# Normalised values of the feed-forward input transposed by DMA for seven of eight tiles, with query maxima and the second weight set moved ahead

## The chip, the cores and the metric

The kernel runs on the 8 cores of one Trainium2 chip. Every core runs the same program on its own rows; no core waits for another. The time is that of the slowest core, in device microseconds. The engines are written as in the profile: PE is TensorE (PEld its weight load), DVE is VectorE, ACT is ScalarE, POOL is GpSimd and SP is SyncE, which here only issues DMAs.

## The reference

One pre-norm transformer layer on x of 4 x 2048 x 2048:

```
x = x + attention(layernorm(x))     # 16 query heads in 4 groups, head size 128, rotary
x = x + ffn(layernorm(x))           # hidden size 5632

def attention(x):                   # per group g, head h
    q, k, v = x @ w_aq, x @ w_ak, x @ w_av
    p = softmax(causal(rope(q) @ rope(k).T / sqrt(128)))
    return sum over g, h of (p @ v) @ w_ao
def ffn(x):                         # weights: (int - 128) * scale of the row
    return linear(silu(linear(x, gate)) * linear(x, up), down)
```

Each sequence has 2048 positions, which are 16 tiles of 128 rows.

## The kernel before

A core handles half of one sequence: every second tile of 128 rows is its own (`OWN` = 8), and it computes keys and values of all 16 tiles. The order of work on each engine is written out by hand; engines meet at semaphores, and each engine does its own list strictly in order. The stages, one after the other, are:

1. Normalise and transpose all 16 tiles, then keys, values and the first queries (`stage_a`).
2. Attention: 16 heads of 12 units (`unit(U)`, `u` is the unit within the head). A unit is one pair of score products (L422), one exponential on ACT (L676), a mask or a sum of two halves on DVE (`mask_or_sum`, L880 or L886) and, two units later, the products with V and with ones (`weighted`, L444, L452, L455). Between them PE makes the next head's queries (L393) into bank 7, and at u = 9 and 10 the sums of their squares, also in bank 7 (`norms_q`, L407). DVE takes the maximum of each (`max_q`, L849) at u = 10 and 11. The second `norms_q` writes the bank that the first `max_q` reads, so it waits for it (`qmax_done`). DVE's rotation of the next queries is cut in parts (`part_q`, L788 to L798) spread over the units.
3. Output projection (`project(k, p)`, L490): per own tile k four groups of 16 matmuls. DVE adds the residual (L958, `r_done`) into `rt[k % 2]` and takes statistics, ACT normalises into `x2n[k % 2]` (L706, `x2n_done`). PE transposes `x2n` of tile k-1 (16 transposes of 128x128, L505) between groups 1 and 2 of tile k, and ACT copies the result from PSUM to `x2T` (L710, `t2_ev`). The last tile is transposed after the first product of stage 4. From tile 5 on, DVE forms sums and differences of `x2T` for stage 4 (`x_sums(j)`, L942 to L948), which need tiles j and j+4. SP loads the residual input (`xo`, L255) and stores `rt` to memory (`r_buf`, L258), one of each per tile.
4. Gate and up: 44 sets of weights (`NSET`), each used in 7 products of 8 matmuls (`product(q, k)`, L536; a seven-product scheme for 2x2 blocks) in the order `PLACE = (2, 5, 1, 4, 3, 7, 6)`. A set is loaded by POOL's queue (L318), offset by ACT (`dequantize`, L696, two halves), and completed by DVE with five derived pieces (`weight_piece`, L929). PE waits for all five pieces before a set's first product.
5. Down projection (L573), scale, residual and output.

POOL's queue may load set 1 and 2 only when the last projection group is done (`ao_mm` at 32).

Of the kernel before, what the change touches and what calls it, by code (L numbers as in the profile page):

```python
# [28 lines left out]
NQ = 2 * HEADS  # L29
# [4 lines left out]
def sems(nc, *names):  # L34
    return [nc.alloc_semaphore(n) for n in names]
# [64 lines left out]
def build():  # L100
    nc = bass.Bass("TRN2", target_bir_lowering=False)
# [88 lines left out]
    def bankb(b):  # L190
# [36 lines left out]
    def sync(y):  # L227
        def x_load(t):
            i, _, held = x_place(t)
            if held is not None:  # L230
                y.wait_ge(xln_done, held + 1)
            y.dma_start(xst[i].ap(), dx[t * 128:(t + 1) * 128, :]).then_inc(x_in[i], 16)

        x_load(0)
        y.dma_start(ident.ap(), dident).then_inc(const_in, 16)
        y.dma_start(ones.ap(), dones).then_inc(const_in, 16)
        y.dma_start(mask.ap(), dmask).then_inc(const_in, 16)
        x_load(1)
        x_load(2)
        x_load(3)  # L240
        y.dma_start(cosT[0].ap(), dcos[:, 0:1024]).then_inc(tab_in, 16)
        y.dma_start(sinT[0].ap(), dsin[:, 0:1024]).then_inc(tab_in, 16)
        for t in range(4, NT):
            x_load(t)
            if t == 7:
                y.dma_start(cosT[1].ap(), dcos[:, 1024:2048]).then_inc(tab2_in, 16)
                y.dma_start(sinT[1].ap(), dsin[:, 1024:2048]).then_inc(tab2_in, 16)
                y.dma_start(sgt.ap(), dsg).then_inc(sc_in, 16)
                y.dma_start(sut.ap(), dsu).then_inc(sc_in, 16)
        y.wait_ge(pvz_mm, NU)  # L250
        y.wait_ge(q_mm, NQ)
        for k in range(OWN):
            if k >= 2:
                y.wait_ge(r_done, 4 * (k - 1))
            y.dma_start(xo[k % 2].ap(), dx[k * 128:(k + 1) * 128, :]).then_inc(xo_in[k % 2], 16)  # L255
            if k >= 1:
                y.wait_ge(r_done, 4 * k)
                y.dma_start(drbuf[(k - 1) * 128:k * 128, :],  # L258
                            rt[(k - 1) % 2].ap()).then_inc(r_out[(k - 1) % 2], 16)
        y.wait_ge(r_done, 4 * OWN)  # L260
        y.dma_start(drbuf[(OWN - 1) * 128:OWN * 128, :],
                    rt[(OWN - 1) % 2].ap()).then_inc(r_out[(OWN - 1) % 2], 16)
        y.wait_ge(r_out[0], 16 * OWN // 2)
        y.wait_ge(r_out[1], 16 * OWN // 2)
        y.wait_ge(m_mm[6], NSET)
        y.dma_start(sdb.ap(), bass.AP(dsd.tensor, 0, [[0, 128], [1, M]])).then_inc(sd_in, 16)
        for t in range(OWN):
            y.dma_start(rsl[t].ap(), drbuf[t * 128:(t + 1) * 128, 0:512]).then_inc(rs_in[t], 16)
        for n in range(4 * OWN):
            mc4, t = n // OWN, n % OWN  # L270
            y.wait_ge(out_done, n + 1)
            y.dma_start(dout[t * 128:(t + 1) * 128, mc4 * 512:(mc4 + 1) * 512],
                        ost[t].ap()).then_inc(o_out[t], 16)
            if mc4 < 3:
                y.dma_start(rsl[t].ap(), drbuf[t * 128:(t + 1) * 128, (mc4 + 1) * 512:
                                               (mc4 + 2) * 512]).then_inc(rs_in[t], 16)
        for t in range(OWN):
            y.wait_ge(o_out[t], 16 * 4)
# [52 lines left out]
    def tensor(e):  # L331
# [131 lines left out]
        for U in range(NU + 2):  # L463
# [4 lines left out]
            h, u = U // NH, U % NH  # L468
# [25 lines left out]

        def transpose_x2(k):
            e.wait_ge(x2n_done, k + 1)
            if k == 0:
                e.wait_ge(lnz_done, NQ)
                e.wait_ge(qmax_done, NQ)
            for i in range(2):  # L500
                if k:
                    e.wait_ge(t2_ev, 2 * k - 1 + i)
                for c in range(8):
                    mc = 8 * i + c
                    mm = e.transpose(bankb(6 + i)[:, c * 128:(c + 1) * 128],  # L505
                                     x2n[k % 2].ap()[:, mc * 128:(mc + 1) * 128], ident.ap())
                mm.then_inc(t2_mm, 1)

        for k in range(OWN):
            project(k, 0)  # L510
            project(k, 1)
            if k:
                transpose_x2(k - 1)
            project(k, 2)
            project(k, 3)

# [35 lines left out]
        e.wait_ge(xs_done, 20)  # L552
        for k in (3, 7, 6):
            product(0, k)
        for q in range(1, NSET):
            e.wait_ge(ws_done, 5 * (q + 1))
            for k in PLACE:
                product(q, k)
# [37 lines left out]
    def scalar(s):  # L596
# [101 lines left out]
        for k in range(OWN):  # L698
            if k == 4:
                dequantize(0, 0)  # L700
                dequantize(0, 1)
            scale_and_offset(k, bn2_step, rs2_step)
            if k >= 2:
                s.wait_ge(t2_mm, 2 * (k - 1))
            r = rst.ap()[:, (k % 3) * 4:(k % 3) * 4 + 4]
            s.activation(x2n[k % 2].ap(), rt[k % 2].ap(), AF.Identity, bias=r[:, 2:3],  # L706
                         scale=r[:, 1:2]).then_inc(x2n_done, 1)
            for i in range(2):
                s.wait_ge(t2_mm, 2 * k + i + 1)
                s.copy(bass.AP(x2T, 8 * i * 1024 + k * 128,  # L710
                               [[MCN * 1024, 128], [1024, 8], [1, 128]]),
                       bankb(6 + i)).then_inc(t2_ev, 1)
# [21 lines left out]
        for q in range(NSET):  # L734
            keep(q, 2, 0, f_done, s2_done)
            keep(q, 5, 1, h_done, s5_done)
            if q % 2 == 0:
                if q == 0:
                    s.wait_ge(r_out[1], 16 * OWN // 2)
                s.wait_ge(c21_done, q + 1)  # L740
                silu(q // 2, 0, 1)
                s.wait_ge(c12_done, q + 1)
                silu(q // 2, 1, 0)
            if q == 0:
                dequantize(1, 0)
                dequantize(1, 1)
            if q + 2 < NSET:
                dequantize(q + 2, 0)
                dequantize(q + 2, 1)
            if q % 2 == 0:  # L750
                s.wait_ge(c11_done, q + 1)
                silu(q // 2, 2, 0)
                s.wait_ge(c22_done, q + 1)
                silu(q // 2, 3, 1)

    def vector(v):
# [137 lines left out]

        for U in range(NU + 2):
            h, u = U // NH, U % NH
            if h + 1 < HEADS and u in (10, 11):
                max_q(2 * h + 2 + (u == 11))
            if U < NU:
                mask_or_sum(U)  # L900
            if U >= 2 and (U - 2) % NH in (3, 11):
                evict_o(2 * ((U - 2) // NH) + ((U - 2) % NH == 11))
            if h + 1 < HEADS:
                a, b = 2 * h + 2, 2 * h + 3
                if u == 4:
                    part_q(0, a)
                    part_q(1, a)
                elif u == 5:
                    part_q(2, a)
                elif u == 6:  # L910
                    part_q(3, a)
                elif u == 8:
                    part_q(0, b)
                elif u == 11:
                    part_q(1, b)
                    bias_q(h + 1)
            if u < 2 and 1 <= h < HEADS:
                part_q(2 + u, 2 * h + 1)
# [13 lines left out]
        def x_sums(j):  # L932
# [5 lines left out]
            def new(t):  # L938
                return bass.AP(t, 128 * j, [[8 * 512, 128], [512, 8], [1, 128]])

            v.wait_ge(t2_ev, 2 * (j + 5))
            v.tensor_tensor(new(xs1), part(0, 0), part(1, 1), ALU.add).then_inc(xs_done, 1)  # L942
            v.tensor_tensor(new(xs7), part(1, 0), part(1, 1), ALU.add).then_inc(xs_done, 1)
            v.wait_ge(xs_done, 5 * j + 2)
# [59 lines left out]
        for q in range(NSET):  # L1004
# [15 lines left out]
            v.wait_ge(m_mm[3], q + 1)  # L1020
            v.wait_ge(e_done, q + 1)
            v.tensor_tensor(cs[1].ap(), cs[1].ap(), m[3], ALU.add).then_inc(c12_done, 1)
            v.wait_ge(c21_done, q + 1)
            free_sum(q, 2)
            v.tensor_tensor(cs[2].ap(), cs[0].ap(), t, ALU.add).then_inc(f_done, 1)
            v.wait_ge(c12_done, q + 1)
            free_sum(q, 3)
            v.tensor_tensor(cs[3].ap(), cs[1].ap(), t, ALU.add).then_inc(h_done, 1)
            if up:
                gated(q, 0, c21_done, 1)  # L1030
                gated(q, 1, c12_done, 0)
# [6 lines left out]
            if up:  # L1038
                gated(q, 2, c11_done, 0)
                gated(q, 3, c22_done, 1)  # L1040
            if q == 0:
                next_set(0)

        v.wait_ge(sd_in, 16)
        for mc4 in range(4):
# [108 lines left out]
```

## Time and profile before

| | |
|---|---|
| median of 3 runs | 1471.24 us (1469.56 to 1471.36) |
| the profiled execution, its own time | 1471.4 us |
| its span on the slowest core (core 2) | 1469.6 us |
| spans of the 8 cores | 1465.3 to 1469.6 us, granted clock 0.990 to 0.993 |
| PE busy | 1384.6 us, 94% |
| DVE busy | 848.4 us, 58% |
| ACT busy | 633.9 us, 43% |
| chain that ended last | PE 88%, DMA 4%, ACT 3%, DVE 2%, issue 2% |

The span is from the first to the last instruction of the slowest core; 1.8 us of the execution's time lie outside it. A start in a timeline is in us from the span's start. PE's matmuls overlap: a matmul of 512 columns is shown with 0.38 us, while the next starts about 0.22 us after it, so for PE the starts tell the pace.

### The profile page before, as it was taken

How to read it: one execution, taken by the hardware profiler on the slowest of the kernel's cores; microseconds unless marked ns; L12 is line 12 of the kernel's file. 1: busy time of each engine (PE TensorE's matmuls, PEld its weight loads, DVE VectorE, ACT ScalarE, POOL GpSimd, SP SyncE). 2: the span in 40 equal slices, each digit the busy share in tenths (PEclk: the TensorE clock that was granted, in tenths of full speed). 3: DMA queues.
4: the chain of work that ended last, by engine and by line, in shares of the span. 5: the costliest groups of instructions: out<-in, count | busy, mean ns of one | idle time of the engine just before them, and what ended most of it. 6: DMA issues, size and time to landing. Idle time of an engine off the chain costs nothing.

```text
span 1469.6 us, 21177 instructions; the slowest of 8 cores (1465.3 to 1469.6 us)
## 1 busy us (share of the span) xinstructions
PE 1384.6 (94%) x6792; PEld 655.9 (45%) x6928; DVE 848.4 (58%) x1464; ACT 633.9 (43%) x762; POOL 125.6 (9%) x208
## 2 busy tenths in 40 slices
PE   2589999999999899889999999999999999999998
PEld 2245444444444444434444444444444444444443
DVE  3575456666666435667878787878787513131313
ACT  5566157777777434445454555555555100000000
POOL 0000011111111000000000000000010000000000
PEclk9989999999999999989999999999999999999999
DMA  9942033332210744454444444444444747576662
GB/s 243 250 142 42 3 58 59 58 58 52 49 31 1 169 147 139 115 86 89 89 86 87 87 87 87 86 87 87 87 87 86 163 84 165 104 159 112 143 118 70
DMA packets 40138, 145.20 MB, mean 99 GB/s; under 512 B 4960, under 2 KB 5088, under 8 KB 35808
## 3 DMA queue, kind: packets, MB, share of 16 engines
q0 software_dynamic: 24768, 90.19, 35.2%
q1 hardware_dynamic: 15264, 53.66, 11.8%
q8 instruction: 59, 0.97, 0.3%
q14 instruction: 47, 0.39, 0.1%
HBM read 217.23 MB, written 16.78 MB: 159 GB/s over the span
## 4 chain that ended last, share of the span: by engine, by line
PE 88%; DMA 4%; ACT 3%; DVE 2%; issue 2%; SPq 0%; DVEq 0%; ACTq 0%
PE ps L536 36%; PE ps L573 21%; PE ps L490 7%; PE ps L393 7%; PE ps L374 4%; DMA a_xst<-x_kv 4%; PE ps L444 3%; PE ps L422 3%; PE ps L359 3%; PE ps L455 2%; ACT a_PT L676 2%; DVE s_qmx L849 1%; PE ps L339 1%; PE ps L452 0%; PE ps L505 0%
## 5 line engine op out<-in xcount | busy, mean ns | idle before, releaser
L536 PE MATMUL ps<-c_x2T,d_ws 128*128 128x512 bf16 x1380 | 319.6, 382 | 8.3 <-DVE d_ws L929 4.8
L573 PE MATMUL ps<-e_wd,d_gu 128*128 128x512 bf16 x1380 | 302.6, 379 | 1.5
L536 PE MATMUL ps<-d_xs,d_ws 128*128 128x512 bf16 x1034 | 241.2, 380 | 1.1
L536 PEld LDWEIGHTS ps<-c_x2T,d_ws 128*128 128x128 bf16 x1408 | 138.4, 98 | 175.3 <-issue 11.5
L696 ACT ACTIVATE d_ws<-d_ws,s_zpv 128x2048 bf16<-128x2048 bf16 x88 | 171.0, 1991 | 104.9 <-DMA d_ws<-w_gu 104.9
L573 PEld LDWEIGHTS ps<-e_wd,d_gu 128*128 128x128 bf16 x1408 | 137.7, 98 | 166.1
L676 ACT ACTIVATE a_PT<-ps,s_nbq 128x1024 bf16<-128x1024 f32 x192 | 168.8, 899 | 62.2 <-PE ps L422 57.8
L536 PEld LDWEIGHTS ps<-d_xs,d_ws 128*128 128x128 bf16 x1056 | 103.5, 98 | 125.4 <-issue 1.4
L929 DVE TENSOR_TENSOR d_ws<-d_ws 128x1024 bf16<-128x1024 bf16 x220 | 138.0, 686 | 17.0 <-ACT d_ws L696 17.0
L973 DVE TENSOR_SCALAR e_wd<-e_wd 128x2048 bf16<-128x2048 bf16 x44 | 30.3, 694 | 196.8 <-DMA e_wd<-w_d 192.2
L393 PE MATMUL ps<-a_xlT,a_wq 128*128 128x512 bf16 x496 | 129.4, 379 | 1.3 <-DVE s_qmx L849 0.5
L490 PE MATMUL ps<-a_wo,a_oT 128*128 128x512 bf16 x500 | 110.5, 380 | 0.6
L720 ACT ACTIVATE d_gsil<-d_cs,s_sgt 128x512 f32<-128x512 f32 x88 | 61.0, 715 | 105.7 <-DVE d_cs L1019 80.1
L422 PE MATMUL ps<-a_qT,a_KT 128*128 128x512 bf16 (+3 forms) x384 | 93.7, 326 | 5.6 <-ACT a_PT L676 2.9
L318 POOL DMA_DIRECT2D d_ws<-w_gu x88 | 46.5, 532 | 602.8 <-PE ps L536 466.7
L444 PE MATMUL ps<-a_PT,a_VT 128*128 128x512 bf16 (+2 forms) x383 | 93.5, 326 | 0.6 <-DVE a_PT L880 0.5
L490 PEld LDWEIGHTS ps<-a_wo,a_oT 128*128 128x128 bf16 x512 | 49.8, 98 | 58.8
L732 ACT COPY d_cs<-ps 128x512 f32<-128x512 f32 x88 | 48.9, 578 | 49.2 <-PE ps L536 29.7
L393 PEld LDWEIGHTS ps<-a_xlT,a_wq 128*128 128x128 bf16 x512 | 47.6, 98 | 50.3 <-issue 4.1
L886 DVE TENSOR_TENSOR a_psm<-a_PT 128x512 bf16<-128x512 bf16 x64 | 27.2, 425 | 63.5 <-ACT a_PT L676 37.0
L359 PE MATMUL ps<-a_xlT,a_wk 128*128 128x512 bf16 x244 | 59.5, 393 | 4.3 <-ACT a_xlT L624 3.8
L880 DVE TENSOR_TENSOR a_PT<-a_PT,a_mask 128x256 bf16<-128x256 bf16 x128 | 37.1, 290 | 44.8 <-ACT a_PT L676 43.7
(84 smaller groups left out, 1297.5 us busy)
## 6 DMA issues: line engine op xcount, KB each, us to landing
d_ws<-w_gu POOLq DMA_DIRECT2D x88, 512.0 KB, 8.0
e_wd<-w_d POOLq DMA_DIRECT2D x44, 512.0 KB, 5.6
a_xst<-x_kv SPq DMA_DIRECT2D x16, 1024.0 KB, 17.8
a_wq<-w_q POOLq DMA_DIRECT2D x16, 512.0 KB, 6.5
a_wo<-w_o POOLq DMA_DIRECT2D x16, 512.0 KB, 8.8
c_xo<-x_kv SPq DMA_DIRECT2D x8, 1024.0 KB, 8.0
r_buf<-c_rt SPq DMA_DIRECT2D x8, 1024.0 KB, 5.3
e_rsl<-r_buf SPq DMA_DIRECT2D x32, 256.0 KB, 7.3
```

Of the source, the lines that this page charges most:

```text
L359: mm = e.matmul(bank(2 + i % 2), wk[g].ap()[:, mc * 128:(mc + 1) * 128], xlT[c].ap()[:, mc * 512:(mc + 1) * 512], start=(mc == 0), stop=(m ...
L374: mm = e.matmul(bank(4 + t % 2), xlT[c].ap()[:, mc * 512 + j * 128:mc * 512 + (j + 1) * 128], wv[mc // 4].ap()[:, (mc % 4) * 512:(mc % 4 + ...
L393: mm = e.matmul(bank(7), wq[h % 3].ap()[:, mc * 128:(mc + 1) * 128], xlT[c].ap()[:, mc * 512:(mc + 1) * 512], start=(mc == 0), stop=(mc == ...
L422: mm = e.matmul(bank(2 * (U % 2) + j)[:, c0:512], KT.ap()[:, g * T + j * 1024 + kp * 128: g * T + j * 1024 + (kp + 1) * 128], qT[h % 2].ap ...
L444: e.matmul(bank(4 + half)[:, c0:512], VT.ap()[:, (8 * j + kp) * 512 + g * 128:(8 * j + kp) * 512 + (g + 1) * 128], PT[U % 4].ap()[:, j * 5 ...
L490: mm = e.matmul(bank(n % 6), oT.ap()[:, h * 1024 + k * 128:h * 1024 + (k + 1) * 128], wo[h].ap()[:, p * 512:(p + 1) * 512], start=(h == 0) ...
L536: mm = e.matmul(bank(m_bank(q, k)), wset[q % 3].ap()[:, w0 + c * 128:w0 + (c + 1) * 128], moving[k](c), start=(c == 0), stop=(c == 7))
L573: return e.matmul(bank(DBANK[t]), guT[hc].ap()[:, t * 128:(t + 1) * 128], wd[i % 5].ap()[:, hh * 512:(hh + 1) * 512], start=(hc == 0), sto ...
L676: s.activation(PT[U % 4].ap().rearrange("p (j q) -> p j q", j=2)[:, :, c0:512], bank(2 * (U % 2), 2).rearrange("p (j q) -> p j q", j=2)[:, ...
L696: s.activation(half, half, AF.Identity, bias=zpv.ap()).then_inc(wz_done, 1)
L720: s.activation(gsil[i].ap(), cs[i].ap(), AF.Silu, scale=sgt.ap()[:, 2 * p + row:2 * p + row + 1]).then_inc(silu_done, 1)
L929: v.tensor_tensor(w[:, dst:dst + 1024], w[:, one:one + 1024], w[:, two:two + 1024], op).then_inc(ws_done, 1)
```

## The change

There are three parts. First, tiles 0 to 6 of `x2n` are transposed by 16 DMA transposes each of 128x128, issued from SP's queue with semaphores of their own (`x2_in`), in place of PE's transposes and ACT's copies; tile 7 stays on PE. Second, DVE's `max_q` is done at u = 9 and 10, and `part_q(0, b)` at u = 10 instead of 8. Third, the second weight set is offset by ACT ahead of the first `silu`, its pieces are formed by DVE inside the first set's block, and PE waits for the pieces one product at a time.

```diff
+        def x2_transpose(k):
+            y.wait_ge(x2n_done, k + 1)
+            for mc in range(MCN):
+                y.dma_start_transpose(
+                    x2T.ap()[:, mc * 1024 + k * 128:mc * 1024 + (k + 1) * 128],
+                    x2n[k % 2].ap()[:, mc * 128:(mc + 1) * 128]).then_inc(x2_in[k % 2], 16)
+
         for k in range(OWN):
             if k >= 2:
                 y.wait_ge(r_done, 4 * (k - 1))
             y.dma_start(xo[k % 2].ap(), dx[k * 128:(k + 1) * 128, :]).then_inc(xo_in[k % 2], 16)
+            if k >= 2:
+                x2_transpose(k - 2)
             if k >= 1:
                 y.wait_ge(r_done, 4 * k)
                 y.dma_start(drbuf[(k - 1) * 128:k * 128, :],
                             rt[(k - 1) % 2].ap()).then_inc(r_out[(k - 1) % 2], 16)
+        x2_transpose(OWN - 2)
...
             project(k, 1)
-            if k:
-                transpose_x2(k - 1)
             project(k, 2)
...
-        e.wait_ge(t2_ev, 8)
+        e.wait_ge(x2_in[0], 2 * 16 * MCN)
+        e.wait_ge(x2_in[1], 2 * 16 * MCN)
         product(0, 2)
         transpose_x2(OWN - 1)
-        e.wait_ge(t2_ev, 2 * OWN)
+        e.wait_ge(x2_in[0], 4 * 16 * MCN)
+        e.wait_ge(x2_in[1], 3 * 16 * MCN)
+        e.wait_ge(t2_ev, 2)
...
-        for q in range(1, NSET):
+        for k, pieces in zip(PLACE, (2, 2, 3, 3, 3, 4, 5)):
+            e.wait_ge(ws_done, 5 + pieces)
+            product(1, k)
+        for q in range(2, NSET):
...
             if k >= 2:
-                s.wait_ge(t2_mm, 2 * (k - 1))
+                s.wait_ge(x2_in[k % 2], (k // 2) * 16 * MCN)
...
-            if h + 1 < HEADS and u in (10, 11):
-                max_q(2 * h + 2 + (u == 11))
+            if h + 1 < HEADS and u in (9, 10):
+                max_q(2 * h + 2 + (u == 10))
...
-                elif u == 8:
+                elif u == 10:
                     part_q(0, b)
...
-            v.wait_ge(t2_ev, 2 * (j + 5))
+            if j < 3:
+                v.wait_ge(x2_in[j % 2], (j // 2 + 3) * 16 * MCN)
+            else:
+                v.wait_ge(x2_in[1], 3 * 16 * MCN)
+                v.wait_ge(t2_ev, 2)
+            if j == 0:
+                v.wait_ge(x2_in[1], 2 * 16 * MCN)
...
+            if q == 0:
+                weight_piece(1, 0)
+                weight_piece(1, 1)
...
+            if q == 0:
+                for i in range(2, 5):
+                    weight_piece(1, i)
...
-            if q == 0:
-                next_set(0)
```

SP's list at the start of the projection, before: `c_xo` is the residual input, `c_rt` the finished tile, the digit behind the name the buffer.

```order
L255 DMA c_xo1_111<-x_kv 128x2048
L258 DMA r_buf<-c_rt0_112 128x2048
L255 DMA c_xo0_110<-x_kv 128x2048
L258 DMA r_buf<-c_rt1_113 128x2048
L255 DMA c_xo1_111<-x_kv 128x2048
```

The same place in the changed kernel:

```order
L263 DMA c_xo1_111<-x_kv 128x2048
L268 DMA r_buf<-c_rt0_112 128x2048
L263 DMA c_xo0_110<-x_kv 128x2048
L256 DMA_TRANSPOSE c_x2T_109<-c_x2n0_114 128x128 x16
L268 DMA r_buf<-c_rt1_113 128x2048
L263 DMA c_xo1_111<-x_kv 128x2048
L256 DMA_TRANSPOSE c_x2T_109<-c_x2n1_115 128x128 x16
```

Between a tile's load and the store of the tile behind it there now stand 16 transposes, and in front of them a wait for ACT's normalised tile.

DVE's list in one head, from unit 8 to the first row of the next head, before (`a_psm` is the sum of two halves, `a_PT` with `a_mask` the masking, `s_qmx` the maxima, `a_t` the rotation's parts, `s_nbq` the next head's bias):

```order
L886 TENSOR_TENSOR a_psm0_81<-a_PT0_66 128x512
L788 TENSOR_TENSOR a_t1_79<-a_qraw1_88,a_cos0_73 128x512
L880 TENSOR_TENSOR a_PT1_67<-a_PT1_67,a_mask_108 128x2x128
L849 TENSOR_REDUCE s_qmx<-ps 128x1
L886 TENSOR_TENSOR a_psm1_82<-a_PT2_68 128x512
L849 TENSOR_REDUCE s_qmx<-ps 128x1
L856 TENSOR_SCALAR s_qmx<-s_qmx,s_k2s 128x2
L880 TENSOR_TENSOR a_PT3_69<-a_PT3_69,a_mask_108 128x2x128
L790 TENSOR_TENSOR a_t2_80<-a_qraw1_88,a_sin0_75 64x512
L861 TENSOR_SCALAR s_nbq<-s_qmx 128x2
```

The same place in the changed kernel:

```order
L898 TENSOR_TENSOR a_psm0_81<-a_PT0_66 128x512
L861 TENSOR_REDUCE s_qmx<-ps 128x1
L892 TENSOR_TENSOR a_PT1_67<-a_PT1_67,a_mask_108 128x2x128
L861 TENSOR_REDUCE s_qmx<-ps 128x1
L868 TENSOR_SCALAR s_qmx<-s_qmx,s_k2s 128x2
L898 TENSOR_TENSOR a_psm1_82<-a_PT2_68 128x512
L800 TENSOR_TENSOR a_t1_79<-a_qraw1_88,a_cos0_73 128x512
L892 TENSOR_TENSOR a_PT3_69<-a_PT3_69,a_mask_108 128x2x128
L802 TENSOR_TENSOR a_t2_80<-a_qraw1_88,a_sin0_75 64x512
L873 TENSOR_SCALAR s_nbq<-s_qmx 128x2
```

The first maximum now stands directly behind the sum of unit 8, two places earlier; the first part of the rotation has gone behind both maxima.

DVE's list in the block of the first weight set, before (`d_ed`, `d_cs` are the products' sums, `d_ws1` the second weight set):

```order
L1019 TENSOR_TENSOR d_cs0_172<-d_cs0_172,ps 128x512
L1022 TENSOR_TENSOR d_cs1_173<-d_cs1_173,ps 128x512
L1025 TENSOR_TENSOR d_cs2_174<-d_cs0_172,d_ed0_170 128x512
L1028 TENSOR_TENSOR d_cs3_175<-d_cs1_173,d_ed0_170 128x512
L1034 TENSOR_TENSOR d_cs2_174<-d_cs2_174,ps 128x512
L1037 TENSOR_TENSOR d_cs3_175<-d_cs3_175,ps 128x512
L929 TENSOR_TENSOR d_ws1_120<-d_ws1_120 128x1024 x5
```

The same place in the changed kernel:

```order
L1037 TENSOR_TENSOR d_cs0_172<-d_cs0_172,ps 128x512
L1040 TENSOR_TENSOR d_cs1_173<-d_cs1_173,ps 128x512
L941 TENSOR_TENSOR d_ws1_120<-d_ws1_120 128x1024 x2
L1046 TENSOR_TENSOR d_cs2_174<-d_cs0_172,d_ed0_170 128x512
L1049 TENSOR_TENSOR d_cs3_175<-d_cs1_173,d_ed0_170 128x512
L941 TENSOR_TENSOR d_ws1_120<-d_ws1_120 128x1024 x3
L1058 TENSOR_TENSOR d_cs2_174<-d_cs2_174,ps 128x512
```

The five pieces of set 1 now come in two lots, ahead of the four last sums of set 0 rather than behind them.

## Rows read from the trace of the kernel before

**Rows 1.** The page, parts 1 and 4: busy time, and the chain that ended last.

```profile
PE 1384.6 (94%) x6792; PEld 655.9 (45%) x6928; DVE 848.4 (58%) x1464; ACT 633.9 (43%) x762; POOL 125.6 (9%) x208
PE 88%; DMA 4%; ACT 3%; DVE 2%; issue 2%; SPq 0%; DVEq 0%; ACTq 0%
```

**Rows 2.** Waits of PE: who for whom, us in total, times, longest.

```profile
PE ps L407 <- DVE s_qmx L849: 11.5, 15, 0.8
```

**Rows 3.** Timeline of PE in one head: start, length, engine, line [idle before].

```profile
265.11 0.38 PE L452 MATMUL ps<-a_psm,s_ones 128*128 128x512 bf16 x1
266.25 0.38 PE L407 MATMUL ps<-a_sqq,s_ones 128*128 128x512 bf16 x1 [0.76 <-DVE s_qmx L849]
...
268.41 0.38 PE L452 MATMUL ps<-a_psm,s_ones 128*128 128x512 bf16 x1
```

**Rows 4.** Timeline of DVE in the same head.

```profile
264.27 0.42 DVE L886 TENSOR_TENSOR a_psm<-a_PT 128x512 bf16<-128x512 bf16 x1 [1.83 <-PE ps L455]
264.62 0.69 DVE L788 TENSOR_TENSOR a_t<-a_qraw,a_cos 128x512 f32<-128x512 f32 x1
265.22 0.28 DVE L880 TENSOR_TENSOR a_PT<-a_PT,a_mask 128x256 bf16<-128x256 bf16 x1
265.42 0.68 DVE L849 TENSOR_REDUCE s_qmx<-ps 128x1 f32<-128x512 f32 x1
```

**Rows 5.** Timeline of ACT in the same head (units 8, 9 and 10).

```profile
262.98 3.12 ACT L676 ACTIVATE a_PT<-ps,s_nbq 128x1024 bf16<-128x1024 f32 x3
```

**Rows 6.** Timeline of ACT: tile 0 and tile 6 normalised.

```profile
513.65 2.09 ACT L706 ACTIVATE c_x2n<-c_rt,s_rst 128x2048 bf16<-128x2048 f32 x1
...
601.95 2.09 ACT L706 ACTIVATE c_x2n<-c_rt,s_rst 128x2048 bf16<-128x2048 f32 x1
```

**Rows 7.** Timeline of PE: one tile's transposes in the projection.

```profile
605.25 1.06 PE L505 MATMUL ps<-s_ident,c_x2n 128*128 128x128 bf16 x16
```

**Rows 8.** Timeline of SP's queue: how long it takes to issue a DMA.

```profile
511.56 1.10 SPq L255 DMA_DIRECT2D c_xo<-x_kv  x1
...
585.09 0.38 SPq L255 DMA_DIRECT2D c_xo<-x_kv  x1
599.38 0.33 SPq L258 DMA_DIRECT2D r_buf<-c_rt  x1
```

**Rows 9.** Instructions of line 237, the mask's load (128 rows of 512 bytes).

```profile
L237 SPq DMA_DIRECT2D a_mask<-masks x1: 817/817/817, 2.4 to 2.4; - x1
```

**Rows 10.** Instructions of line 272, the output's stores: from issue to landing.

```profile
DMA to landing us min/median/max: 2.3/5.0/12.9
```

**Rows 11.** Timeline of DVE: first and last operation of `x_sums(2)`, and line 1022.

```profile
615.39 0.69 DVE L942 TENSOR_TENSOR d_xs<-c_x2T 128x1024 bf16<-128x1024 bf16 x1
...
618.19 0.69 DVE L948 TENSOR_TENSOR c_x2T<-c_x2T 128x1024 bf16<-128x1024 bf16 x1
...
631.40 0.69 DVE L1022 TENSOR_TENSOR d_cs<-d_cs,ps 128x512 f32<-128x512 f32 x1 [1.11 <-PE ps L536]
```

**Rows 12.** Timeline of PE from the first to the third weight set.

```profile
625.24 2.53 PE L536 MATMUL ps<-d_xs,d_ws 128*128 128x512 bf16 x8
...
631.06 3.62 PE L536 MATMUL ps<-d_xs,d_ws 128*128 128x512 bf16 x16
639.43 1.01 PE L536 MATMUL ps<-c_x2T,d_ws 128*128 128x512 bf16 x2 [4.76 <-DVE d_ws L929]
...
646.64 3.62 PE L536 MATMUL ps<-c_x2T,d_ws 128*128 128x512 bf16 x16
...
653.55 3.62 PE L536 MATMUL ps<-c_x2T,d_ws 128*128 128x512 bf16 x16
```

**Rows 13.** Window behind PE's pause: length, busy times (PE first), granted clock, DMA share, GB/s.

```profile
639.40:643.40 4.00, 3.74 (x9) 1.46 (x11) 2.98 (x5) 2.50 (x4) 0.00 (x0) 0.50 1.04 202
```

**Rows 14.** Loads of weight set 1: from issue (613.8 and 614.3) to landing.

```profile
DMA to landing us min/median/max: 8.8/10.7/12.6
```

**Rows 15.** Timeline of ACT: the offsets of sets 1 and 2.

```profile
632.81 7.67 ACT L696 ACTIVATE d_ws<-d_ws,s_zpv 128x2048 bf16<-128x2048 bf16 x4
```

More of the change, by code:

```diff
@@ L211, in build @@
         "x2n_done", "t2_mm", "t2_ev")
+    x2_in = sems(nc, "x2_in0", "x2_in1")
     xo_in = sems(nc, "xo_in0", "xo_in1")
@@ L496, in transpose_x2 @@
             e.wait_ge(x2n_done, k + 1)
-            if k == 0:
-                e.wait_ge(lnz_done, NQ)
-                e.wait_ge(qmax_done, NQ)
+            e.wait_ge(lnz_done, NQ)
+            e.wait_ge(qmax_done, NQ)
             for i in range(2):
-                if k:
-                    e.wait_ge(t2_ev, 2 * k - 1 + i)
                 for c in range(8):
@@ L511, in tensor @@
             project(k, 1)
-            if k:
-                transpose_x2(k - 1)
             project(k, 2)
@@ L707, in scalar @@
                          scale=r[:, 1:2]).then_inc(x2n_done, 1)
-            for i in range(2):
-                s.wait_ge(t2_mm, 2 * k + i + 1)
+            for i in range(2 if k == OWN - 1 else 0):
+                s.wait_ge(t2_mm, i + 1)
                 s.copy(bass.AP(x2T, 8 * i * 1024 + k * 128,
@@ L736, in scalar @@
             keep(q, 5, 1, h_done, s5_done)
+            if q == 0:
+                dequantize(1, 0)
+                dequantize(1, 1)
             if q % 2 == 0:
@@ L743, in scalar @@
                 silu(q // 2, 1, 0)
-            if q == 0:
-                dequantize(1, 0)
-                dequantize(1, 1)
             if q + 2 < NSET:
@@ L1028, in vector @@
             v.tensor_tensor(cs[3].ap(), cs[1].ap(), t, ALU.add).then_inc(h_done, 1)
+            if q == 0:
+                for i in range(2, 5):
+                    weight_piece(1, i)
             if up:
@@ L1040, in vector @@
                 gated(q, 3, c22_done, 1)
-            if q == 0:
-                next_set(0)
         v.wait_ge(sd_in, 16)
```

## The prediction

> **What bounds the kernel now.** I read the page first. PE is busy for 94% of the span, and the chain of work that ended last is PE for 88% [rows 1]. So only two things shorten the kernel: instructions that leave PE, and waits of PE that end. Then I read who waited for whom on PE, and the timelines of PE and of the engines it waits for at three places: within a head, in the projection, and where the first weight sets meet. Last I read SP's queue, which gets the work that PE gives up.
>
> **The heads.** In each of 15 heads PE waits up to 0.8 us for the first maximum, 11.5 us in all [rows 2]. In the head shown, L452 starts at 265.11 and would give way 0.22 us later, at 265.33; the second sum of squares (L407) starts at 266.25 [rows 3]. The true loss is 0.92 us, since the 0.76 us shown begin at the modelled end. DVE shows why: behind the sum of unit 8 (from 264.27) it first does a part of the rotation (from 264.62, 0.69 us) and a masking (from 265.22), and only at 265.42 the maximum, which ends at 266.10; PE starts 0.15 us later [rows 3, 4]. In the changed order the maximum stands where the rotation stood: 264.62 + 0.68 = 265.30, and PE can start at 265.45. The loss falls from 0.92 to 0.12 us, a gain of 0.80 us per head and 15 x 0.80 = 12.0 us.
>
> What could be late next is DVE, which now has a maximum, a scalar operation, the sum of unit 10 and the rotation part in one stretch. The second maximum can begin at about 265.85 (L407 from 265.45, 0.38 long) and ends at 266.55; the scalar operation and the sum of unit 10 (0.42 long as in rows 4) end by 267.3. PE needs that sum at 268.41 - 0.80 = 267.6 [rows 3]. The cover is 0.3 us: without it the gain would be that much less. ACT is no obstacle: its three exponentials of units 8 to 10 end at 266.10 in either order [rows 5]. The bounds are 0.92 (no loss left, 13.8 us) and nothing, if the wait only changes its place. I take 12.0.
>
> **The projection.** The normalisation of tile 0 starts at 513.65 and that of tile 6 at 601.95: 88.3 / 6 = 14.72 us per tile [rows 6]. Without a wait 32 matmuls take 653.55 - 646.64 = 6.91 us, 0.216 each [rows 12], so a tile's 64 matmuls take 13.82 us. The 16 transposes between them [rows 7] thus cost 0.90 us per tile of PE's time. Seven tiles leave PE: 7 x 0.90 = 6.3 us. ACT's copies cost nothing now and give nothing. This holds if the DMA transposes keep up, which is the open cost of the change.
>
> SP's list per tile is one load (0.38 us), one store (0.33 us), gaps of about 0.1, and now 16 transposes of i us each [rows 8]: P = 16 i + 0.8. Two things must hold. P must stay under PE's 13.82 us per tile, or SP falls behind tile after tile. And tile 6 must land before DVE's sums make PE late. Those begin at 615.39 and the last one ends at 618.88, so five take 3.49 us [rows 11]; PE needs the first result of the next five for the product at 625.24 [rows 12], which is 618.9 with the 6.3 us gone. Back from there: 618.9 - 0.15 - 0.69 - 3.49 = 614.6. Tile 0 is normalised at 515.74 [rows 6]; a queue that never rests lands tile 6 at 515.74 + 7 P + 2.3, where 2.3 is the shortest time from issue to landing of SP's stores [rows 10]. So 7 P may be 96.5, P 13.8. Both give the same point, i = 0.81 us. Above it each 0.01 us costs 1.12 us, as 7 x 16 transposes stand on the path.
>
> No row shows a DMA transpose. The nearest rows are SP's own DMAs: 0.33 and 0.38 us at rest [rows 8], 0.82 us for the mask with 128 short rows of 512 bytes [rows 9], and 1.10 us for one load of the residual [rows 8]. The transposes have 128 rows of 256 bytes. 0.33 us gives P = 6.1, far inside; 0.82 us gives P = 13.9 and costs 1 us; 1.10 us gives P = 18.4 and costs 7 x 4.6 = 32 us. I take a value between 0.33 and 0.82, as three of the four rows lie there, so the loss is zero, and keep 1.10 for the range. A short delay of DVE's sums for tiles 4 and 5 is covered, since PE writes six banks in turn and may be five groups of 16 matmuls (5 x 3.45 us) ahead of DVE. ACT waits for a transfer two tiles back, which is harmless below the same point.
>
> The Trainium skill speaks to this from both sides. "Advanced Engine Details and Errata", section X-Bar Transpose (TRN2), says that transposing DMAs are as fast as ordinary ones; by that rule the sum stands. "VectorE: DVE Perf Modes", section The three transpose paths, gives 1309 ns for one 128x128 transposed by DMA; taken as an estimate of the queue's time for each, P would be 21.7 us and the kernel slower by about 30 us. No row here shows which of them holds.
>
> **Where the weight sets meet.** Set 0 ends with the 16 matmuls from 631.06, which give way at 631.06 + 16 x 0.216 = 634.51. Set 1 starts at 639.43, because all five pieces must be ready, and set 2 starts at 653.55 [rows 12]. Behind the pause PE's clock was granted at 0.50 [rows 13], the 1.2 GHz level, and set 1 took 14.12 us where 56 matmuls take 56 x 0.216 = 12.1. Without the pause set 2 would start at 634.51 + 12.09 = 646.60: a gain of 6.95 us, 4.9 of it the wait and 2.0 the clock.
>
> Is the pause gone? Set 1's second load lands at 614.3 + 12.6 = 626.9 [rows 14]; four offsets take 7.67 us, so two end by 630.8 [rows 15]. DVE ends line 1022 at 632.09 [rows 11] and then forms two pieces in 1.4 us: 633.5, ahead of 634.51. The third is asked for 16 matmuls later, at 638.0, and is ready at about 635.6 (two sums and a piece). All of these move earlier together with the projection. The cost is that ACT's first `silu` comes behind the offsets, at 630.8; its input is the sum that DVE forms just before line 1022 (631.40), so it is late by less than 1 us, and PE needs nothing of it in this set. If the loads land later than computed, two us of the gain go. Bounds 4.9 and 7.0; I take 6.9.
>
> **Sum.** 12.0 + 6.3 + 6.9 = 25.2 us. The profiled execution took 1471.4 us (span 1469.6, and 1.8 outside it), the median of the runs is 1471.24, so the two are interchangeable: 1471.4 - 25.2 = 1446.2 us.
>
> **The rivals.**
>
> *SP's queue becomes the bound (slower).* If a transpose holds the queue for more than 0.81 us, SP falls behind, DVE's sums and then PE's second product wait. For it speaks that the queue has been held for 1.10 us by one DMA [rows 8], and that 112 small DMAs replace 7 us of PE. Against it, the three shorter rows. At 1.10 us: 1471.4 - 25.2 + 32 = 1478 us. It decides at i = 0.81 + 25.2 / 112 = 1.035 us; above that the kernel is slower than before. The Trainium skill's 1309 ns, named above, would be this rival's far end.
>
> *The same, but only in part.* With i between 0.81 and 1.03 the kernel is faster by less: at 0.92 the loss is 12 us, so 1458 us. Landing times longer than 2.3 us (the median of the row is 5.0 [rows 10]) act the same way and cost at most 2.7 us at the edge.
>
> *The maxima give nothing.* The wait moves to the sum of unit 10 or to the next head's bias, and the heads stay as long as they are: 1471.4 - 13.2 = 1458 us. Against it stands the 0.3 us of cover.
>
> *The weight set is late anyway.* The loads of set 1 begin only when the projection ends, and would have to take 1 us longer than they did to matter. It would give 1448 to 1453 us; little speaks for it.
>
> **Chances.** Forecast 0.58; partial lateness of the transposes 0.10; heads or weight set without gain 0.04; slower by SP's queue 0.28. Predicted is the forecast, 1446.2 us, its own range 1442 to 1450. The low end is 13.8 + 6.3 + 7.0 = 27.1, 1444, less 2 for what ends waits that I do not price. For 8 in 10 the range must take in most of the slower case: up to 1484, which is i = 1.15. About 0.04 lies below 1442 and 0.16 above 1484. A measurement of this kernel can tell 0.2%, about 3 us, from no change: faster 0.70, same 0.03, slower 0.27.
>
> **What the changed profile would show.** Heads: PE's wait for DVE's maximum ahead of the sum of squares near 0 in place of 11.5 us, a head about 18.4 us long. Projection: 13.8 us from tile to tile, transposes issued by SP at under 0.81 us each, and none of DVE's sums or PE's products waiting for a transfer of `c_x2T`. Weight sets: no pause before set 1 and no clock of 0.50 behind it. The prediction is wrong if SP's transposes follow each other at 1 us or more: then PE stands at the second product of the first set, for some 11 us per tenth of a us above 0.81, and the clock falls there too.

## The result, and the profile after

The changed kernel takes 1507.17 us (median, 1506.17 to 1507.53), the kernel before in the same session 1471.3 us. The ratio is 1.0245, with a 95% interval of 1.0228 to 1.0263: 36 us slower, where the prediction said 25 us faster and its range ended at 1484. Kernel times here and below are medians of executions in the fast state; in a second, slower state, which any kernel can meet, the cores of a die run at a lower granted clock.

The page of the changed kernel, parts 1 and 4, answers to [rows 1]:

```profile
PE 1389.0 (92%) x6816; PEld 650.1 (43%) x6816; DVE 845.0 (56%) x1464; ACT 620.5 (41%) x748; POOL 125.9 (8%) x208
PE 82%; SPq 10%; DMA 4%; DVE 1%; ACT 1%; issue 1%; DVEq 0%; ACTq 0%
```

SP's queue, which held 0% of the chain, now holds 10% of it: 150 us in which nothing but the issuing of DMAs decided the time. Part 4 names line 256, the transposes. The waits of PE (us in total, times, longest) show where it arrives:

```profile
PE ps L501 <- DVE c_rt L976: 31.1, 2, 25.6
PE ps L513 <- ACT c_x2n L718: 28.1, 1, 28.1
...
PE ps L542 <- ACT c_x2T L722: 1.6, 1, 1.6
...
PE ps L404 <- DVE s_qmx L861: 0.5, 1, 0.5
PE ps L542 <- DVE d_xs L960: 0.3, 1, 0.3
```

Two things are gone: the 11.5 us for the maxima of [rows 2] and the 4.8 us before the second weight set of [rows 12]. Two things are new. PE waits 31.1 us for DVE to free a bank in the projection, and 28.1 us for the last normalised tile, where it waited 4.1 us before. Neither wait names SP: DVE and ACT stand between. The waits of those two on DMAs in this stretch:

```profile
DVE d_xs L960 <- DMA c_x2T<-c_x2n: 59.3, 3, 32.4
...
DVE c_rt L976 <- DMA c_xo<-x_kv: 38.1, 4, 15.4
...
ACT c_x2n L718 <- DMA c_x2T<-c_x2n: 21.7, 3, 8.8
```

DVE waits for the transposes themselves, and also for residual loads (`c_xo`), which stand behind transposes in SP's list. DVE does its own list in order, so its first sums of `x2T` (L960, which need tile 4) hold up the next tile's residual (L976), and with it PE, which goes on at 621.97:

```profile
617.67 0.69 DVE L960 TENSOR_TENSOR d_xs<-c_x2T 128x1024 bf16<-128x1024 bf16 x1 [32.39 <-DMA c_x2T<-c_x2n]
...
621.13 0.69 DVE L976 TENSOR_TENSOR c_rt<-ps,c_xo 128x512 f32<-128x512 f32 x1
```

The sums on tile 5 do the same one tile later (from 647.51, after 20.1 us of waiting); tile 7's residual and normalisation come behind them, and that is PE's 28.1 us.

And SP's queue itself (start, length), with the statistics of its line below (ns, shortest/median/longest):

```profile
503.97 20.31 SPq L256 DMA_TRANSPOSE c_x2T<-c_x2n  x16
524.39 0.52 SPq L268 DMA_DIRECT2D r_buf<-c_rt  x1
525.01 0.37 SPq L263 DMA_DIRECT2D c_xo<-x_kv  x1
525.51 22.14 SPq L256 DMA_TRANSPOSE c_x2T<-c_x2n  x16
...
640.88 21.84 SPq L256 DMA_TRANSPOSE c_x2T<-c_x2n  x16
```

```profile
L256 SPq DMA_TRANSPOSE c_x2T<-c_x2n x112: 1093/1234/2520, 504.0 to 661.5; - x112
DMA to landing us min/median/max: 2.4/2.4/10.6
```

One transpose of 128x128 holds SP for 1.23 us in the median, where its plain DMAs at rest take 0.33 to 0.38 us [rows 8]. The first of a tile, just behind a store and a load, take about 2 us, and some of the last two tiles 2.5. Seven tiles need 662.72 - 503.97 = 158.8 us, 22.7 us each, while PE gives 13.8 us per tile. Half of the transposes land 2.4 us after the issue begins. Only those behind the tile's store and load land later, up to 8.9 us in tiles 0 to 4. Between 500 and 600 us the packets of SP's queue took 41% of the DMA engines' time; in the run with eight transposes per tile, described below, they took 74% and nothing was lost (packets, MB, share):

```profile
q1 hardware_dynamic: 11612, 12.17, 41.1%
```

```profile
q1 hardware_dynamic: 17614, 16.44, 74.4%
```

So SP is the bound, not the transfer.

### The profile page after: what moved, and what is told of

It is laid out like the page before. It is cut to its first block, busy times and chain, and to the rows that moved or that the text cites. A ratio compares the mean times of both kernels' runs of the same rounds, so it can differ in the third digit from the quotient of the medians.

```text
span 1506.0 us, 21170 instructions; the slowest of 8 cores (1496.8 to 1506.0 us)
## 1 busy us (share of the span) xinstructions
PE 1389.0 (92%) x6816; PEld 650.1 (43%) x6816; DVE 845.0 (56%) x1464; ACT 620.5 (41%) x748; POOL 125.9 (8%) x208
## 4 chain that ended last, share of the span: by engine, by line
PE 82%; SPq 10%; DMA 4%; DVE 1%; ACT 1%; issue 1%; DVEq 0%; ACTq 0%
PE ps L542 35%; PE ps L585 20%; SPq L256 10%; PE ps L404 7%; PE ps L433 4%; PE ps L455 4%; PE ps L385 4%; DMA a_xst<-x_kv 4%; PE ps L370 3%; PE ps L466 2%; PE ps L501 1%; PE ps L463 1%; PE ps L418 1%; PE ps L350 1%; ACT a_PT L688 0%
## 5 line engine op out<-in xcount | busy, mean ns | idle before, releaser
L501 PE MATMUL ps<-a_wo,a_oT 128*128 128x512 bf16 x512 | 115.5, 389 | 31.1 <-DVE c_rt L976 31.1
L455 PE MATMUL ps<-a_PT,a_VT 128*128 128x512 bf16 (+3 forms) x384 | 93.7, 326 | 0.7 <-DVE a_PT L892 0.7
L616 ACT ACTIVATE s_rst<-s_mv,s_epsv 128x1 f32<-128x1 f32 x24 | 7.2, 299 | 150.3 <-DVE s_rst L783 150.3
L1010 DVE SCALAR_TENSOR_TENSOR d_gu<-d_cs,s_sut,d_gsil 128x512 bf16<-128x512 f32 x88 | 62.0, 745 | 0.0
## 6 DMA issues: line engine op xcount, KB each, us to landing
a_xst<-x_kv SPq DMA_DIRECT2D x16, 1024.0 KB, 18.3
```

The source lines that it names most:

```text
L455: e.matmul(bank(4 + half)[:, c0:512], VT.ap()[:, (8 * j + kp) * 512 + g * 128:(8 * j + kp) * 512 + (g + 1) * 128], PT[U % 4].ap()[:, j * 5 ...
L501: mm = e.matmul(bank(n % 6), oT.ap()[:, h * 1024 + k * 128:h * 1024 + (k + 1) * 128], wo[h].ap()[:, p * 512:(p + 1) * 512], start=(h == 0) ...
L1010: v.scalar_tensor_tensor(guT[hc].ap()[:, col:col + 512], cs[i].ap(), sut.ap()[:, hc:hc + 1], gsil[i].ap(), ALU.mult, ALU.mult).then_inc(gu ...
```

## Experiments

In each session the kernels ran on one chip beside the kernel before; the ratios, and the gains worked out from them, are to that. Intervals are 95%.

**The other two parts, without DMA transposes.** The first is the kernel before with this edit alone:

```diff
-            if h + 1 < HEADS and u in (10, 11):
-                max_q(2 * h + 2 + (u == 11))
+            if h + 1 < HEADS and u in (9, 10):
+                max_q(2 * h + 2 + (u == 10))
...
-                elif u == 8:
+                elif u == 10:
                     part_q(0, b)
```

> The kernel before with the second part alone (maxima at u = 9 and 10, the rotation part at u = 10). Theory: the heads gain 15 x 0.80 = 12.0 us whatever happens in the projection, so 1471.3 - 12.0 = 1459.3 us, and PE no longer waits for a maximum before the sums of squares. Rival: the gain in the changed kernel's heads is made only together with something else or is given back at the end of the heads; then 1471 us.

Measured 1460.42 us, ratio 0.9935 (0.9918 to 0.9951): 9.6 us faster, between 7.2 and 12.1. The 12.0 lies at the end of the interval. The 11.5 us of waiting are gone from PE's waits.

The second takes the edits of the weight set alone (offset ahead of `silu`, pieces inside the first block, PE's wait by pieces):

```diff
+        for k, pieces in zip(PLACE, (2, 2, 3, 3, 3, 4, 5)):
+            e.wait_ge(ws_done, 5 + pieces)
+            product(1, k)
...
+            if q == 0:
+                dequantize(1, 0)
+                dequantize(1, 1)
             if q % 2 == 0:
...
+            if q == 0:
+                weight_piece(1, 0)
+                weight_piece(1, 1)
...
+            if q == 0:
+                for i in range(2, 5):
+                    weight_piece(1, i)
...
```

> The kernel before with the third part alone (second weight set offset and completed earlier, PE waits piece by piece). Theory: the pause of 4.9 us before set 1 and the 2.0 us at the granted clock of 0.50 behind it both go: 1471.3 - 6.9 = 1464.4 us. Rival: without the late projection of the changed kernel the loads of set 1 land too late, so the pause shrinks but stays; 1466 to 1469 us.

Measured 1464.59 us, ratio 0.9962 (0.9947 to 0.9977): 5.6 us faster, 3.4 to 7.8. The pause before set 1 is gone from PE's waits.

Both edits together, on the kernel before:

> Both parts of the two runs above, with all eight tiles transposed on PE as before. Theory: the DMA transposes alone made the changed kernel slow, and the two other gains add: 1471.3 - 12.0 - 6.9 = 1452.4 us, 55 us less than the changed kernel. Rival: the parts hide one another or the transposes' loss is partly theirs; then above 1456 us.

Measured 1451.05 us, ratio 0.9869 (0.9849 to 0.9889): 19.3 us faster, 16.3 to 22.2, with 18.9 expected. The single gains, 9.6 and 5.6, make 15.2, which agrees with 19.3 within their intervals. Neither part costs anything, so the loss of the changed kernel belongs to the DMA transposes alone.

**The same bytes in fewer instructions.** Lines 255 to 258 of the changed kernel become one DMA per tile:

```diff
-            for mc in range(MCN):
+            for i in range(1):
                 y.dma_start_transpose(
-                    x2T.ap()[:, mc * 1024 + k * 128:mc * 1024 + (k + 1) * 128],
-                    x2n[k % 2].ap()[:, mc * 128:(mc + 1) * 128]).then_inc(x2_in[k % 2], 16)
+                    bass.AP(x2T, 16 * i * 1024 + k * 128,
+                            [[MCN * 1024, 128], [1024, 16], [1, 128]]),
+                    x2n[k % 2].ap()[:, i * 2048:(i + 1) * 2048]).then_inc(x2_in[k % 2], 16)
```

> The changed kernel with one DMA transpose of 128x2048 per tile in place of 16 of 128x128; same bytes, same places. Theory 1: SP's 1.23 us are paid per instruction, so SP is held for some 2 us per tile instead of 22, all three gains stand, 1471.3 - 25.2 = 1446 us. Rival (theory 2): the time is paid per 128x128 block, wherever the instruction's border lies; SP is held for about 20 us per tile and the kernel stays at about 1500 to 1507 us. In between (part fixed, part per block): the break-even with the kernel of the run before this one is a hold of about 13 us per tile.

Measured 1445.77 us, ratio 0.9836 (0.9821 to 0.985): 24.1 us faster, 22.0 to 26.3. The prediction's sum was 25.2, and this kernel keeps its condition. Each tile now holds SP for 2 to 4.6 us (start, length):

```profile
517.01 3.11 SPq L256 DMA_TRANSPOSE c_x2T<-c_x2n  x1
526.15 0.33 SPq L269 DMA_DIRECT2D r_buf<-c_rt  x1
526.57 0.38 SPq L264 DMA_DIRECT2D c_xo<-x_kv  x1
530.88 4.62 SPq L256 DMA_TRANSPOSE c_x2T<-c_x2n  x1
```

The tile period is 530.88 - 517.01 = 13.87 us: PE's pace.

**Is the loss in proportion, or does it begin where SP falls behind PE?** With 8 instructions of two blocks per tile:

```diff
-            for mc in range(MCN):
+            for i in range(8):
                 y.dma_start_transpose(
...
+                    bass.AP(x2T, 2 * i * 1024 + k * 128,
+                            [[MCN * 1024, 128], [1024, 2], [1, 128]]),
+                    x2n[k % 2].ap()[:, i * 256:(i + 1) * 256]).then_inc(x2_in[k % 2], 16)
```

> The changed kernel with 8 DMA transposes per tile, each of two 128x128 blocks. From 1.23 us for one block and 3.1 us for sixteen, an instruction costs 1.1 us fixed and 0.13 us per block. Theory (fixed cost per instruction, and a loss only where a tile's list on SP passes PE's 13.8 us): 8 x 1.36 + 0.8 = 11.7 us per tile, inside, so 1446 us like the run with one instruction. Rival (any number of instructions above one costs in proportion): half of the changed kernel's 61 us over the run with one instruction, about 1476 us.

Measured 1445.72 us, ratio 0.9827 (0.9811 to 0.9842): no loss at all, though half of the instructions are still there, and 30 us below the rival's 1476. Their median is 1.247 us, a tile's eight take 10.2 to 11.1; with the store and the load that is about 12 us, under PE's 13.8.

With 12 per tile:

```diff
-            for mc in range(MCN):
+            for first, count in [(mc, 1) for mc in range(8)] + [(mc, 2) for mc in (8, 10, 12, 14)]:
...
```

> The changed kernel with 12 DMA transposes per tile, 8 of one block and 4 of two. Theory: 8 x 1.23 + 4 x 1.36 + 0.8 = 16.1 us per tile, or 17.8 with the longer ones that the changed kernel shows (mean 1.37 where the median is 1.23), so 7 x 2.3 to 7 x 4.0 above PE's 13.8: 1446 + 16 to 28 = 1462 to 1474 us. Rival (no threshold, in proportion to the number of instructions): 1445.8 + 61.4 x 11/15 = 1491 us.

Measured 1479.51 us, ratio 1.0054 (1.0036 to 1.0072), 33.8 us above the run with eight. The loss begins between the two: going from 8 to 12 costs 34 us where going from 1 to 8 cost nothing, and the proportional rival wanted 1491. The size was 5.5 us beyond my range. SP's list took 18.3 us per tile here (520.69 to 612.16 in five), which gives 7 x 4.5 = 31 us; for the rest see the late landings below.

**Order on SP, or SP's time?** The residual loads and the stores moved to POOL:

```diff
+                for k in range(OWN):
+                    if k >= 2:
+                        q.wait_ge(r_done, 4 * (k - 1))
+                        q.dma_start(drbuf[(k - 2) * 128:(k - 1) * 128, :],
+                                    rt[k % 2].ap()).then_inc(r_out[k % 2], 16)
+                    q.dma_start(xo[k % 2].ap(),
+                                dx[k * 128:(k + 1) * 128, :]).then_inc(xo_in[k % 2], 16)
...
```

> The changed kernel with its 16 transposes per tile, but the residual loads and the stores of the finished tiles issued from POOL's queue. Theory: the transposes' own time on SP is the bound, so only the 0.9 us of load and store per tile goes: 7 x 0.9 = 6 us less than 1507, about 1501 us. Rival: DVE and PE are late because the loads and stores stand behind the transposes (the changed kernel's DVE waits 38 us for the residual); then most of the loss goes and the kernel comes to 1460 to 1475 us.

Measured 1511.90 us, ratio 1.0276 (1.0258 to 1.0295). The rival falls: with the queue free of everything else nothing is won. My own 1501 was wrong too. SP's 112 transposes ran without a break and did end sooner after their start:

```profile
508.54 154.18 SPq L256 DMA_TRANSPOSE c_x2T<-c_x2n  x112
```

That is 154.2 us against 158.8, but they began 4.6 us later, so they ended at the same 662.7. The later start goes with POOL's residual loads: the first weight set stood ahead of them, and the first two landed 13.4 to 16.9 us after issue, where SP's took 10.2 at most. That this is the cause is argued, not shown. The last transposes then landed late, and PE waited for them:

```profile
PE ps L545 <- DMA c_x2T<-c_x2n: 8.6, 1, 8.6
```

**Is it the instruction or the bytes?** Each block by two DMAs of 64 rows, 32 per tile:

```diff
-            for mc in range(MCN):
+            for mc, r in [(mc, r) for mc in range(MCN) for r in (0, 64)]:
                 y.dma_start_transpose(
-                    x2T.ap()[:, mc * 1024 + k * 128:mc * 1024 + (k + 1) * 128],
-                    x2n[k % 2].ap()[:, mc * 128:(mc + 1) * 128]).then_inc(x2_in[k % 2], 16)
+                    x2T.ap()[:, mc * 1024 + k * 128 + r:mc * 1024 + k * 128 + r + 64],
+                    x2n[k % 2].ap()[r:r + 64, mc * 128:(mc + 1) * 128]).then_inc(x2_in[k % 2], 16)
```

> The changed kernel with each 128x128 block transposed by two DMAs of 64 rows: 32 per tile, same bytes. Theory (the time is per instruction): 32 x 1.2 + 0.8 = 39 us per tile, 1446 + 7 x (39 - 13.8) = 1622 us, each transpose held for about 1.2 us. Rival (the time is that of the data): each is held for about 0.65 us and the kernel stays at 1507 us.

One execution, 1645.07 us; the theory said 1622, the rival 1507. A transpose of half the rows takes as long as a whole one:

```profile
L256 SPq DMA_TRANSPOSE c_x2T<-c_x2n x224: 1088/1229/1977, 502.8 to 800.1; - x112
```

From one tile to the next it is 545.43 - 502.82 = 42.6 us, and 7 x (42.6 - 13.8) = 202 on 1446 gives 1648. The 1622 had been reckoned with 1.2 us for each, and the mean is 41.4 / 32 = 1.29.

**Why the last tiles land late.** In the runs with 8, 12 and 16 per tile the transposes issued about when POOL loads weight sets 1 and 2 landed up to 9.2, 14.7 and 10.6 us after their issue. The median is 2.4 to 3.7, and the latest of the earlier tiles, beside SP's own loads and stores, took 7.9 to 8.9 us. The next kernel takes the run with eight and lets POOL wait for the last transposes:

```diff
             if i == 1:
                 q.wait_ge(ao_mm, NPC)
+                q.wait_ge(x2_in[0], 4 * 16 * 8)
```

> The kernel with 8 DMA transposes per tile, where POOL now loads weight sets 1 and 2 only when the last transposes have landed. There the last tile's transposes are issued by 594.4, PE's product waits 3.3 us for them and DVE's sums 7.8 us. Theory: they land late because the weight loads run on the same DMA engines; without them they land about 2.4 us after issue, both waits go, but set 1 now lands about 3 us later, which its cover of 1 us does not hold, so the time is 1446 us give or take 2. Rival: they are late from what stands in SP's own queue (store, load, transposes); then both waits stay and set 1 is later by some 9 us, about 1452 us.

With the weights loaded beside them (the run with eight: waits on the transposes in us in total, times, longest, then how long the last tile's eight took to land):

```profile
DVE d_xs L961 <- DMA c_x2T<-c_x2n: 10.7, 3, 7.8
```

```profile
DMA to landing us min/median/max: 2.4/2.4/9.2
```

With the weights loaded behind them:

```profile
DVE d_xs L962 <- DMA c_x2T<-c_x2n: 3.7, 3, 1.9
```

```profile
DMA to landing us min/median/max: 2.3/2.3/2.4
```

PE's 3.3 us of waiting for them went as well. What stood in SP's own list was the same in both, so the last tile's late landing comes from the weight loads. The time, 1446.25 us or 0.9825 (0.9807 to 0.9842), is that of the run with eight (0.9827), so the wait had cost nothing there: DVE and PE had cover. In the run with twelve they had not. Tile 5's transposes were all issued by 611.44, and DVE's sums on them began only at 620.97:

```profile
593.68 17.76 SPq L256 DMA_TRANSPOSE c_x2T<-c_x2n  x12
...
620.97 0.69 DVE L961 TENSOR_TENSOR d_xs<-c_x2T 128x1024 bf16<-128x1024 bf16 x1 [17.41 <-DMA c_x2T<-c_x2n]
```

More than nine microseconds instead of some two, on the way to tile 7. It fits the extra 2 to 3 us of that run, but the loads were not held back there, so for twelve this cause is argued and not shown.

**Tile 7 by DMA as well.** In the kernel with one DMA per tile:

```diff
+        x2_transpose(OWN - 1)
...
-        transpose_x2(OWN - 1)
...
-        e.wait_ge(x2_in[1], 3 * 16 * 1)
-        e.wait_ge(t2_ev, 2)
+        e.wait_ge(x2_in[1], 4 * 16 * 1)
```

> The kernel with one DMA transpose per tile, with tile 7 also transposed by DMA. Theory: tile 7's way from ACT's normalised tile to PE's product is 3.1 us on PE and ACT and becomes one DMA of 4.5 us, more beside the loads of the weight sets that run just then (up to 10 us); so 2 to 7 us slower than with tile 7 on PE, 1448 to 1453 us. Rival: PE and ACT lose nothing by waiting and the transfer is as quick as in the projection; 1446 to 1447 us.

Measured 1460.18 us, ratio 0.9917 (0.9896 to 0.9938), 13 to 14 us slower than its neighbours with tile 7 on PE, and twice my upper figure. The one instruction held SP for 10.35 us beside the weight loads (start 602.85), it landed 14.6 us after issue, and PE waited for all of it:

```profile
PE ps L544 <- DMA c_x2T<-c_x2n: 18.7, 1, 18.7
DMA to landing us min/median/max: 4.4/5.3/14.6
```

The four weight loads had been issued from 597.78 on. That they are what delayed it is argued from the run before this one and was not tested here.

**Four per tile,** each of four blocks, written as the run with eight with `range(4)` and `[1024, 4]`:

> The changed kernel with 4 DMA transposes per tile, each of four 128x128 blocks. A row for what one instruction holds SP: 1.23 us at one block, 1.25 at two, 3.1 at sixteen. Theory: a floor of 1.23 us that holds up to a few blocks, then 0.19 us per block; four blocks are held for 1.2 to 1.4 us, SP's list is about 6.5 us per tile and the time is 1446 us, as with 1 or 8 instructions. Rival: time goes with the number of instructions also below the point where SP keeps pace; then between the two others by more than 1 us.

Measured 1447.26 us, ratio 0.9827 (0.9811 to 0.9842), like 1 and 8. Four blocks cost SP what one costs:

```profile
L256 SPq DMA_TRANSPOSE c_x2T<-c_x2n x28: 1180/1234/1354, 505.3 to 592.0; - x28
```

| DMAs per tile | blocks each | SP held, median us | time, us | ratio |
|---|---|---|---|---|
| 1 | 16 | 3.15 | 1445.8 | 0.9836 |
| 4 | 4 | 1.23 | 1447.3 | 0.9827 |
| 8 | 2 | 1.25 | 1445.7 | 0.9827 |
| 12 | 1 and 2 | 1.25 | 1479.5 | 1.0054 |
| 16 (the change) | 1 | 1.23 | 1507.2 | 1.0245 |
| 32 | half | 1.23 | 1645.1 | one execution |

The runs with 1, 4 and 8 can't be told apart. By the ratios each is 24 to 25 us faster than the kernel before, and so about 60 us faster than the changed kernel, which ran in another session.

## Why the prediction was wrong

**The step that failed is the price of one transpose on SP's queue.** The prediction took "a value between 0.33 and 0.82, as three of the four rows lie there". It measured 1.23 us in the median and 22.7 / 16 = 1.42 us with its tile's load and store counted in. All four rows were of plain DMAs; none had a transpose in it, and three agreeing rows of another kind of instruction were taken for evidence about this one. Put into the prediction's own formula, the measured P of 22.7 us gives 1446.2 + 7 x (22.7 - 13.8) = 1508.5 us; 1507.2 was measured. The median of 1.23 us alone would not do: 16 x 1.23 + 0.8 = 20.5 us gives 1493. The other 2.2 us per tile are the longer transposes behind each store and load and the gaps between transposes, for which the formula has no term.

The mechanism and the slope were those of the first rival, and the likelihoods were wrong: it had 0.28. Where the loss is settled was right too. The chain runs through SP until tile 6 has landed at 661.48 + 2.41 = 663.89, and PE's second product follows at 664.35:

```profile
661.48 2.41 DMA c_x2T<-c_x2n
```

In the kernel with one DMA per tile this product starts at 603.10. The 61.3 us between them are nearly the whole difference of the two spans, 1506.0 - 1444.0 = 62.0. But PE did not stand there, as the prediction's sign had it. It stood 1.6 us at the second product, and 25.6 and 28.1 us earlier, as DVE's sums hold up the residual of the tiles behind them. The prediction counted five groups of 16 matmuls as cover for that delay, which is enough for 17 us and not for 32.

The trace lies near what the Trainium skill's page "VectorE: DVE Perf Modes", section The three transpose paths, has for one 128x128 block by DMA, 1309 ns; read as the queue's time, which is an estimate, it gives P = 21.7 us and a kernel of about 1502 us. The queue was held for 1.23 us. The Trainium skill's page "Advanced Engine Details and Errata", section X-Bar Transpose (TRN2), says that transposing DMAs are as fast as ordinary ones. For the time on SP's queue this case's trace does not agree: 1.23 us for a transpose of 128x128 against 0.33 to 0.38 for a plain DMA.

**The upper end of the range** was set at i = 1.15, from one plain load that happened to take 1.10 us. A cost that no row shows had a range made of rows that do not bound it. The prediction itself named a far end for this rival, and the range stopped short of it.

**Heads: as predicted.** PE's two sums of squares (L418) of one head in the changed kernel, the second behind L463, and the first of the next head (answering to [rows 3]):

```profile
242.93 0.38 PE L418 MATMUL ps<-a_sqq,s_ones 128*128 128x512 bf16 x1
...
244.06 0.38 PE L463 MATMUL ps<-a_psm,s_ones 128*128 128x512 bf16 x1
244.40 0.38 PE L418 MATMUL ps<-a_sqq,s_ones 128*128 128x512 bf16 x1
...
261.29 0.38 PE L418 MATMUL ps<-a_sqq,s_ones 128*128 128x512 bf16 x1
```

From L463 to L418 it is 0.34 us, 0.12 above the 0.22 of an unbroken stream: the 0.12 that the prediction left over. A head takes 261.29 - 242.93 = 18.36 us. The run with this part alone gave 9.6 us (7.2 to 12.1) for the 12.0.

**Weight sets: as predicted.** PE goes from set 0 to set 1 without a pause, answering to [rows 12]:

```profile
674.42 3.62 PE L542 MATMUL ps<-d_xs,d_ws 128*128 128x512 bf16 x16
677.88 3.62 PE L542 MATMUL ps<-c_x2T,d_ws 128*128 128x512 bf16 x16
681.33 1.89 PE L542 MATMUL ps<-d_xs,d_ws 128*128 128x512 bf16 x8
```

From 674.42 to 677.88 it is 3.46 us for 16 matmuls, full pace; before there were 8.4 us between the corresponding starts. The run with this part alone gave 5.6 us (3.4 to 7.8) for the 6.9.

**Projection: right where its condition holds.** The 6.3 us of PE's transposes come back when SP keeps pace: the run with one DMA per tile is 5.3 us below the one without DMA transposes (1451.05 to 1445.77, same session). The computed point, P = 13.8 us, lies between 8 and 12 instructions per tile, and both runs came out on their sides of it.

**Landing and clock.** The prediction had the last tile land 2.3 us after issue. In the changed kernel the last transpose did (2.41 us). But the step saw no traffic beside it: with eight per tile it was up to 9.2 us beside the weight loads. Its bound of 2.7 us for late landings also came from the median of [rows 10], 5.0, whose longest is 12.9. And it counted no clock in the projection. Behind PE's long waits the clock was granted at 0.50, the 1.2 GHz level (windows behind the waits of 25.6 and 28.1 us: length, busy times, granted clock, DMA share, GB/s):

```profile
621.90:626.00 4.10, 4.03 (x10) 1.50 (x11) 3.85 (x6) 0.00 (x0) 0.00 (x0) 0.50 0.60 203
664.30:668.20 3.90, 3.57 (x8) 1.03 (x9) 3.69 (x7) 1.66 (x3) 0.00 (x0) 0.50 0.50 204
```

The 32 matmuls behind the first wait took 630.83 - 621.97 = 8.86 us for 6.9, 2.0 us more. They did not lengthen the kernel: PE then waited another 28.1 us, and the chain ran through SP all the while. The second window is hardly an extra loss, as the same product followed a pause and ran at 0.50 before the change too:

```profile
621.80:625.70 3.90, 3.45 (x9) 1.38 (x11) 3.21 (x5) 1.87 (x3) 0.00 (x0) 0.50 1.09 136
```

## What to carry to other kernels

When work moves from a busy engine to a queue, price the queue by instructions, not by bytes, and compare instructions x hold time with the period at which the work arrives. Here the move was free below that period, and above it every repetition added its whole excess. Look also at what stands in order behind a wait for that queue, on DVE here: the wait shows up there, under another name. A kind of instruction that the trace does not hold has no nearest row among other kinds; keep the dear end as a full case, or first measure one. Then choose the number of instructions: here the same bytes in 1 to 8 DMAs per tile turned 36 us of loss into 24 to 25 us of gain.

## What the runs showed of the hardware

- A DMA transpose held SP's queue for 1.23 us whether it moved 64x128, 128x128, two or four blocks of 128x128 (medians 1.229, 1.234, 1.247, 1.234 us), and 3.15 us for sixteen blocks. Up to four blocks the time is the instruction's, not the data's. All of these wrote 128 partitions; fewer were not tried.
- The last tile's eight transposes landed up to 9.2 us after issue beside four weight loads on POOL's queue, and within 2.4 us when these loads waited. Beside SP's own residual load and store the latest took 7.9 to 8.9 us in the runs with 8, 12 and 16 per tile.
- One transpose of sixteen blocks, issued 5 us after the first of four weight loads, held SP for 10.35 us, against 2.0 to 3.5 us for the seven before it in that run.
